# Linear attention with zero-padded values, its heads and state added in PSUM, and its denominators inverted token-major

### Which function is being tuned?

```python
q = elu(q * E**-0.5) + 1.0001;  k = elu(k) + 1.0001      # 16 heads of E = 8, chunks of C = 128
def step(carry, inp):                                     # carry: S (8x8 a head), z (8 a head)
    A = einsum('bhce,bhde->bhcd', qi, ki) * tril
    num = einsum('bhce,bhef->bhcf', qi, S) + einsum('bhcd,bhdf->bhcf', A, vi)
    den = einsum('bhce,bhe->bhc', qi, z) + A.sum(-1)
    o = num / (den[..., None] + 1e-06)
    S = S + einsum('bhce,bhcf->bhef', ki, vi);  z = z + ki.sum(2)
```

### What does the change do?

Zero-padded copies of the linear values let TensorE add the four heads of each 32-channel group and the state's share in one 128x128 PSUM region, so that one multiplication by the reciprocal remains for DVE. One denominator per token and head is computed in iteration 6 of the banded loop, inverted there, spread over 8 channels by GpSimd and transposed in iterations 7 and 8. Of the four score banks of a block DVE masks three; ScalarE copies the fourth and GpSimd masks it. Six buffers hold masked queries instead of three, and three more of these masks stand in the banded loop. Score products wait for their own bank only. The jobs `den` and `inter` are gone, and the work on the hidden layer is put at other places of the loops.

```diff
...
         sg = x1[:, :, :].rearrange("p t c -> p (t c)")[:, 0:2 * FI].rearrange("p (k n) -> p k n", k=2)
-        qfm = [w[:, 0:GH, :] for w in (x1, s0, gate)]
+        qfm = [w[:, k * GH:(k + 1) * GH, :] for k in range(2) for w in (x1, s0, gate)]
...
         lin_a = sig("lin_a", 32)
-        lin_am = sig("lin_am", 32)
-        lin_pv = sig("lin_pv", 32)
+        lin_am = sig("lin_masked_by_vector", 24)
+        lin_raw = sig("lin_copied", T)
+        lin_own = sig("lin_masked_by_gpsimd", T)
+        lin_padded = sig("lin_values_padded", T)
+        lin_pv = sig("lin_pv", T)
+        den_full = sig("denominators_filled", 1)
+        den_out = sig("denominators_read", 1)
+        den_rec = sig("denominators_inverted", 1)
+        den_wide = sig("denominators_spread", 1)
+        rdl_full = sig("lin_rden_transposed", 2)
+        rdl_out = sig("lin_rdenT_ready", 2)
         lin_out = sig("lin_out", T)
...
                         pool.wait_ge(*feat(b, 2))
-                    if n >= 3:
-                        pool.wait_ge(*lin_a(b, 4 * (n - 2)))
-                    pool.tensor_tensor(qfm[n % 3], qf[:, n * P:(n + 1) * P].unsqueeze(1).broadcast_to([P, GH, P]),
+                    if n >= 6:
+                        pool.wait_ge(*lin_a(b, 4 * (n - 5)))
+                    pool.tensor_tensor(qfm[n % 6], qf[:, n * P:(n + 1) * P].unsqueeze(1).broadcast_to([P, GH, P]),
                                        gmask.unsqueeze(2).broadcast_to([P, GH, P]), ALU.mult)\
...
+                def lin_values(n):
+                    if n < 5:
+                        pool.wait_ge(*win_pv(b, T - 1 if n < 2 else T))
+                    else:
+                        pool.wait_ge(*lin_pv(b, n - 4))
+                    pool.tensor_copy(pad_heads(lin_pad[n % 5]), val[:, n, C:2 * C].rearrange("p (h e) -> p h e", e=E0))\
+                        .then_inc(lin_padded.sem, 1)
+
+                def lin_mask(n):
+                    pool.wait_ge(*lin_raw(b, n + 1))
+                    to = am[(4 * n + 3) % 8]
+                    pool.tensor_tensor(to, to, cst[:, C_KLE:C_KLE + P].unsqueeze(1).broadcast_to([P, GH, P]), ALU.mult)\
+                        .then_inc(lin_own.sem, 1)
+
                 for n in range(T + 1):
+                    if n == T - 1:
+                        pool.wait_ge(*den_rec(b, 1))
+                        pool.tensor_copy(lin_rd, z1[:, P:2 * P].rearrange("p (t h) -> p t h", h=H0).unsqueeze(3)
+                                         .broadcast_to([P, T, H0, E0])).then_inc(den_wide.sem, 1)
                     if n < T:
                             win_mask(u)
-                    if n in (2, 3, 4):
+                    if 2 <= n < T:
                         mask_queries(n - 2)
                         state_sums()
-                for n in range(3, T):
-                    mask_queries(n)
+                for n in range(5):
+                    lin_values(n)
+                for n in range(T):
+                    lin_mask(n)
+                    if n < 2:
+                        mask_queries(n + 6)
+                    if n + 5 < T:
+                        lin_values(n + 5)
                 rstd(b, 2, hst[:, 4, :], hst[:, 3, :])
...
                         win_rdenT(n - 1)
+                    if n in (T - 1, T):
+                        act.wait_ge(*rdl_full(b, n - T + 2))
+                        act.activation(rdenT[:, (n - T + 1) * 512:(n - T + 2) * 512], bank(6), ACT.Copy)\
+                           .then_inc(rdl_out.sem, 1)
                     if n in (2, 3):
...
                         win_exps(4 * n + 2)
-                full("inter")
-                act.activation(interT[:, P:L], jflat("inter")[:, P:L], ACT.Copy).then_inc(by_a.sem, 1)
...
-                                         accum_out=hst[:, 2, t:t + 1])
+                def lin_copy(n):
+                    act.wait_ge(*lin_a(b, 4 * n + 4))
+                    if n >= 2:
+                        act.wait_ge(*lin_pv(b, n - 1))
+                    elif n == 0:
+                        act.wait_ge(*win_pv(b, T))
+                    act.activation(am[(4 * n + 3) % 8].rearrange("p j r -> p (j r)"), bank(3), ACT.Copy)\
+                       .then_inc(lin_raw.sem, 1)
+
+                for n in range(T):
+                    lin_copy(n)
+                    for t in range(2 * n, min(2 * n + 2, T)):
+                        act.wait_ge(*fc_full(b, t + 1))
+                        act.activation(hid[:, t, :], bank(4 + t % 2), ACT.Gelu, accum_out=hst[:, 0, t:t + 1])\
+                           .then_inc(fc_gelu.sem, 1)
+                    if n == 5:
+                        act.wait_ge(*hid_mean(b, 1))
+                    if n >= 5:
+                        for t in range(3 * (n - 5), min(3 * (n - 4), T)):
+                            ins = act.activation(h_sq[t], hid[:, t, :], ACT.Square, bias=hst[:, 1, t:t + 1],
+                                                 accum_out=hst[:, 2, t:t + 1])
                 ins.then_inc(hid_sq.sem, 1)
...
                         kv_evac(n - 4)
+                    if n == 6:
+                        dve.wait_ge(*den_full(b, 1))
+                        dve.tensor_scalar(z1[:, 0:P], bank(6)[:, 0:P], 1e-6, None, ALU.add).then_inc(den_out.sem, 1)
                     if n < T:
...
                            .then_inc(scan_out.sem, 1)
-
-                def pick(n):
...
-                    dve.tensor_tensor(am[s % 8][:, :, :], bank(s % 4).rearrange("p (j r) -> p j r", j=GH),
+                    if n == 6:
+                        dve.wait_ge(*den_out(b, 1))
+                        dve.reciprocal(z1[:, P:2 * P], z1[:, 0:P]).then_inc(den_rec.sem, 1)
+
+                def lin_evac(n, g):
+                    dve.wait_ge(*lin_a(b, 4 * n + g + 1))
+                    if n >= 2:
+                        dve.wait_ge(*lin_pv(b, n - 1))
+                    elif n == 0:
+                        dve.wait_ge(*win_pv(b, T))
+                    dve.tensor_tensor(am[(4 * n + g) % 8], bank(g).rearrange("p (j r) -> p j r", j=GH),
                                       bcm(cst[:, C_KLE:C_KLE + P], GH), ALU.mult).then_inc(lin_am.sem, 1)
-                def lin_extract(n):
+                def lin_norm(n):
                     at = slice(n * P, (n + 1) * P)
-                    dve.wait_ge(*lin_pv(b, 4 * n + 4))
-                    link(dve.tensor_reduce(red[:, :], pick(n), X, ALU.add))
-                    src = red
+                    dve.wait_ge(*lin_pv(b, n + 1))
+                    if n == 0:
+                        dve.wait_ge(*rdl_out(b, 2))
+                    dve.tensor_tensor(linT[:, at], bank(6 + n % 2)[:, 0:P], rdenT[:, at], ALU.mult).then_inc(lin_out.sem, 1)
+
+                for n in range(T + 1):
+                    if n < T:
+                        for g in range(3):
+                            lin_evac(n, g)
                     if n:
-                        link(dve.tensor_tensor(red2[:, :], red[:, :], interT[:, at], ALU.add))
-                        src = red2
...
-                    if s == 18:
+                        lin_norm(n - 1)
+                    if n == 2:
+                        dve.wait_ge(wstage_in, 16 * 6)
+                        fp4_scales(link, 0, xn[:, :, :], wdn_rest[:, :].unsqueeze(1))
+                    if n == 5:
                         dve.wait_ge(*fc_gelu(b, T))
                            .then_inc(hid_mean.sem, 1)
-                    if s == 14:
-                        dve.wait_ge(wstage_in, 16 * 6)
...
-                                          ALU.add, ALU.mult).then_inc(hid_norm.sem, 1)
+                dve.wait_ge(*hid_sq(b, 1))
+                dve.tensor_scalar(hst[:, 3, :], hst[:, 2, :], 1.0 / FF, LN_EPS, ALU.mult, ALU.add)\
+                   .then_inc(stat_in.sem, 1)
+                dve.wait_ge(*rstd_out(b, 3))
+                for t in range(T):
+                    dve.tensor_scalar(hid[:, t, :], hid[:, t, :], hst[:, 1, t:t + 1], hst[:, 4, t:t + 1],
+                                      ALU.add, ALU.mult).then_inc(hid_norm.sem, 1)
...
                         pe.wait_ge(*kv_out(b, n - 3))
+                    elif u % 4 == 0 and n == 6:
+                        pe.wait_ge(*den_out(b, 1))
+                    elif u % 4 == 0 and n == 7:
+                        pe.wait_ge(*rdl_out(b, 1))
                     elif u % 4 == 0:
...
                     pe.wait_ge(*win_rdT(b, n))
-                    if n in (2, 3):
+                    if n == 6:
+                        pe.wait_ge(*den_in(b, 1))
+                        heads = cst[:, C_BLK:C_BLK + P].rearrange("p (h e) -> p h e", e=E0)[:, :, 0]
+                        for t in range(T):
+                            ins = mm(bank(6)[:, t * H0:(t + 1) * H0], z2[:, t * P:(t + 1) * P], heads)
+                        ins.then_inc(den_full.sem, 1)
+                    elif n in (T - 1, T):
+                        pe.wait_ge(*den_wide(b, 1))
```

(90 more changed lines are left out.)

### What does the profiler show before the change?

The page is one execution under the profiler, slowest core; times in us unless marked ns, Lnnn a source line. Parts: engine busy times, 40 slices in busy tenths (PEclk is TensorE's granted clock), DMA queues, the critical chain, the costliest instruction groups (busy, mean ns, idle before and its releaser), DMA issues.

```text
span 489.7 us, 6668 instructions; the slowest of 8 cores (476.4 to 489.7 us)
## 1 busy us (share of the span) xinstructions
PE 374.4 (76%) x2475; PEld 242.6 (50%) x2475; DVE 290.1 (59%) x426; ACT 218.4 (45%) x602; POOL 232.0 (47%) x164
## 2 busy tenths in 40 slices
PE   0298778878878675463888366889999899999895
PEld 0147556666655121011676344556666467666564
DVE  1537785556761756868485724665757774676532
ACT  1354666644651311400733105565656754665621
POOL 3470454544862110010479489759400499299500
PEclk9999566655866966656989859989999999999998
DMA  7403000000000000000000000000000000000000
GB/s 211 117 0 109 23 1 1 3 1 1 1 1 1 0 1 0 0 1 0 1 0 1 0 1 2 0 0 1 1 0 1 2 0 2 2 1 0 1 2 21
DMA packets 3824, 6.30 MB, mean 13 GB/s; under 512 B 528, under 2 KB 2896, under 8 KB 3536
## 3 DMA queue, kind: packets, MB, share of 16 engines
q1 hardware_dynamic: 3216, 4.67, 3.4%
q10 hardware_dynamic: 576, 1.20, 0.8%
HBM read 5.61 MB, written 0.26 MB: 12 GB/s over the span
## 4 chain that ended last, share of the span: by engine, by line
PE 62%; DVE 21%; ACT 7%; issue 4%; POOL 3%; DMA 2%; DVEq 0%; POOLq 0%; ACTq 0%
PE pair L1330 48%; PE pair L1633 7%; PE pair L1425 4%; DVE probs L1134 2%; DMA xs<-x 2%; DVE red L1140 2%; POOL st L519 1%; ACT probs L823 1%; DVE probs L1082 1%; DVE tmp L957 1%; PE pair L1351 1%; DVE pair L1068 1%; DVE probs L1126 1%; POOL probs L569 1%; DVE work L1160 1%
## 5 line engine op out<-in xcount | busy, mean ns | idle before, releaser
L1222 DVE TENSOR_REDUCE nm<-pair 128x1 f32<-128x1024 f32 (+3 forms) x64 | 49.7, 818 | 25.6 <-PE pair L1330 25.5
L736 ACT ACTIVATE probs<-pair,nmx 128x128 f32<-128x128 f32 x128 | 45.2, 384 | 13.2 <-DVE nmx L1075 12.9
L643 POOL TENSOR_SCALAR fp_w<-fp_a 128x704 f32<-128x704 f32 (+2 forms) x20 | 43.2, 2159 | 1.8
L627 POOL TENSOR_TENSOR fp_a<-fp_a,qsc 128x704 f32<-128x704 f32 (+2 forms) x4 | 5.9, 1486 | 76.1 <-DVE qsc L981 36.8
L1425 PE MATMUL pair<-cst,probs 128*128 128x128 f32 x128 | 29.0, 368 | 5.9 <-DVE probs L1082 3.4
L569 POOL TENSOR_TENSOR probs<-probs,cst 128x512 f32<-128x512 f32 x17 | 21.5, 1269 | 25.3 <-ACT probs L727 20.8
L1134 DVE TENSOR_TENSOR probs<-pair,cst 128x512 f32<-128x512 f32 x32 | 20.9, 673 | 16.0 <-PE pair L1330 16.0
L823 ACT ACTIVATE probs<-pair,nm 128x1024 f32<-128x1024 f32 (+3 forms) x32 | 25.1, 791 | 11.2 <-DVE nm L1222 11.1
L823 ACT ACTIVATE pb<-pair,nm 128x1024 f32<-128x1024 f32 (+3 forms) x32 | 25.1, 793 | 10.0 <-DVE nm L1222 10.0
L736 ACT ACTIVATION_READ_ACCUMULATOR probs<-pair,nmx 128x1 f32 x128 | 28.6, 224 | 0.0
L1330 PE MATMUL pair<-kT_hi,qT_hi 64*128 64x512 f32 (+1 forms) x96 | 20.7, 426 | 8.0 <-ACT pb L823 3.6
(11 more groups left out here) (282 smaller groups left out, 1018.2 us busy)
## 6 DMA issues: line engine op xcount, KB each, us to landing
wts<-wtab SPq DMA_DIRECT2D x1, 1216.0 KB, 14.0
hw<-head_w SPq DMA_DIRECT2D x1, 1024.0 KB, 6.7
cst<-ctab ACTq DMA_DIRECT2D x1, 523.0 KB, 14.2
xs<-x SPq DMA_DIRECT2D x1, 512.0 KB, 9.0
wv<-wv_t SPq DMA_DIRECT2D x1, 512.0 KB, 4.3
wo<-wo_t SPq DMA_DIRECT2D x2, 256.0 KB, 5.2
wts<-wtab ACTq DMA_DIRECT2D x1, 384.0 KB, 14.3
row<-rtab ACTq DMA_DIRECT2D x1, 256.0 KB, 14.5
```

The lines of the kernel that those rows point to most:

```text
L643: flink(pool.tensor_scalar((fz0 if n == 3 else fz1)[:, 0:size], fa_, op, None, ALU.is_gt))
L736: ins = act.activation(pr[u % 3][:, j, :], S[:, j, P:2 * P], ACT.Exp, bias=nmx[:, u % 4, j:j + 1], accum_out=den[:, u // 4 % 2, h:h + 1])
L1222: dve.tensor_reduce(nm1[:, i % 2, h, j:j + 1], scores_of(j, h), X, ALU.max, negate=True).then_inc(s_max, 1)
```

### How long did it take before?

| | us |
|---|---|
| median of 3 executions (range) | 489.11 (487.30 to 491.58) |
| profiled execution, its own time | 491.48 |
| its span, slowest core (core 1, clock 0.844) | 489.7 |
| spans of the other cores (clock 0.869 to 0.872) | 476.4 to 483.0 |
| busy on core 1: TensorE / DVE / ScalarE / GpSimd | 374.4 / 290.1 / 218.4 / 232.0 |
| shares of the chain that ended last: TensorE / DVE / ScalarE / GpSimd | 62% / 21% / 7% / 3% |
| last window products end, denominator product begins | 154.25 |
| linear loop's first score product begins | 158.48 |
| output projection begins | 230.35 |

### What was expected?

The prediction took a chain, not an engine, to bound the kernel where the change acts. Saving 38 us there, less 5 us charged for the banded loop, gave 33 net of 489, so 456 us, range 444 to 469.

### Faster or slower?

Run time went down by 8.4%.

| | before | after |
|---|---|---|
| median (range), us | 489.7 (487.3 to 491.6) | 448.4 (448.2 to 448.7) |
| ratio, 95% interval | | 0.916 (0.912 to 0.920) |
| span of the slowest core | 489.7 (core 1) | 446.5 (core 3) |
| first reciprocal transposition of the banded loop to first linear score product | 97.1 | 97.4 |
| linear loop: first score product to output projection | 71.9 | 30.6 |

Core 1 of before ran part of the loop at the lower clock longer than its neighbours: on core 2 the linear loop took 65.9 us. The change saved 41 us, nearly all of it in this loop.

A forecast was written before the change was run, and what follows sets the result against it.

The forecast's parts named there:

- Its mechanism: Last window product to output projections: bound by a chain; with DVE's work removed, TensorE becomes the limit, almost continuously busy.
- The step that was mis-sized: Last window product to output projections, 76.1 us before: predicted 38 us, so 38 saved, range 26 to 47.
- a mixed clock: Same stretch: TensorE partly at the lower and partly at the upper clock, 38 us expected.
- the lower level: Same stretch at the lower clock: four blocks of 8.1 us, four of 4.3, given as 50 us.
- the first masks: Same stretch: 2 us for masks, named as part of the 50 us at the lower clock.
- The estimate for the upper level: Same stretch at the upper clock: half the lower clock's time, about 29 us allowing the relay through copy and mask.
- the charge: Banded loop: denominators, their transposes and evictions in three iterations, 1 to 2 us each, plus GpSimd's work; 5 us in all.
- The hidden layer's end: Squares, variance and eight normalisations of the hidden layer may now end last, costing 0 to 3 us.
- The case against: Clock stays low, banded loop loses over 6 us per last iteration, linear loop relays at 8 us a block: 496 us; slower 0.02.
- the relay through ScalarE and GpSimd: Linear loop, in the way to a slower time: copy and mask through these engines take 8 us a block as before.

### Why was the prediction right, and where its size was off?

The prediction gave 456 us (444 to 469), 33 us saved. Measured were 448.4 us, 41 saved (ratio 0.916, 0.912 to 0.920). Its mechanism came as told: with DVE's work out of the linear loop, TensorE sets the pace there and its clock rises. The size of the gain in that loop was set too low.

**The main cause.** The change took DVE's work out of a loop in which TensorE and DVE alternated: DVE was busy 49.3 us in the linear loop before and 19.9 after, and the loop fell from 71.9 to 30.6 us on the slowest core. Four kernels show how much is work and how much is waiting: 489.7 us before; 472.3 with only the score products waiting by bank and the head selection behind the last eviction; 454.0 with everything changed except these waits and this order; 448.4 with both. So what else the change did is worth 36 us by itself and 24 on top of the waits; the waits and the order are worth 17 by themselves and 6 on top of the rest. With the old work and the new waits DVE ran without a gap in a late block, at 5.5 us; with the new work and the old waits TensorE only waited 1.06 us a block. A late block was 7.8 us before and is 2.5 to 3.1 now.

**Which part of the work.** Put back on DVE alone, the head selection cost 8.4 us (456.8), the fourth mask 1.4 (449.8), the denominators nothing beyond the spread of the executions (448.6). All three together cost 14.8 (463.2), where the three alone add to 10.1. They don't add: in the changed kernel DVE is idle part of each block, so the first piece of DVE work partly fills idle time, and once DVE has none left each further piece lengthens the block by its whole length. Between 463.2 and the 472.3 of the kernel before with bank waits lie 9.1 us more, 6.2 of them in the linear loop, where DVE's busy time differs by 4.7; the rest of the 9.1 wasn't taken apart.

**The step that was mis-sized.** From the last window product to the output projection, 76.1 us before, the prediction took a mixed clock and 38 us (from 50 at the lower level and 29 at the upper). The 50 leave out the 2 us for the first masks that they name: four blocks of 8.1 us and four of 4.3 are 49.6 by themselves. Measured were 30.6 us at a granted clock of 0.99. The estimate for the upper level was near, half of 8.1 us for a block with hidden products (4.2 measured) and 29 us in all, and hedging between the levels cost 7 us. Before, TensorE ran the linear loop at 0.67 on the slowest core (0.76 on core 2), with late score products at 2.09 us a block instead of 1.14. The Trainium skill, page "TensorE: Matmul & The Clock Gate", section "What's actually happening", says that the clock has the two levels 1.2 and 2.4 GHz, depending on how busy the array has been. The traces agree with the two levels: 2.09 against 1.14 us for the same score products, and 3.78 against 1.98 us for the same hidden pair.

**How much of the gain is the clock.** A part, not the cause: at the upper clock the kernel before still took 7.3 us for a block with hidden products (core 2), against 4.2 after. On the slowest core two such blocks ran at the lower clock and took 3 us more each than on core 2 (10.3 against 7.3, 12.8 against 9.9), and four late ones lost 0.95 each in their score products: 2 x 3 + 4 x 0.95, about 10 us, is an estimate of what the clock gave there, 4 on the other cores. That the clock follows how dense TensorE's work is, is shown by coincidence only: no run changed the clock alone. With 1.06 us of waiting in each 3.6 us block it still stayed at 1.00.

**The banded loop.** The prediction charged 5 us for the denominators and query masks put into it; the wide products that left the stretch behind it were already counted in its 76.1 us. On core 3 the last two periods between its reciprocal transpositions grew from 20.7 to 26.9 us (26.0 on core 2), and the step behind them, from 8.2 to 5.4, shrank by less than the 3.8 us of the wide products that left it. Counted as the prediction did, from the first reciprocal transposition to the linear loop without the wide products, the charge was 6.4 us on core 3 and 4.6 between the slowest cores (92.8 to 97.4), so 5 was about right. What it buys is the time of the wide products behind the loop, and no more: with the denominators put back there the kernel took 448.6 us, the same within the spread of the executions. The biggest piece wasn't foreseen: eight products of only 16 columns took 3.59 us at a clock of 0.50, more than the two products of 512 columns that they replaced (2.74 at 0.72).

**The hidden layer's end.** The prediction allowed 0 to 3 us and took none in its sum. TensorE waits 1.89 us for the hidden layer's normalisations before it transposes, but from the output projection to the `mixed` product it is still 6.5 us, a little less than before (6.95, and 8.0 on the other cores, where the output projection ran at the lower clock for longer).

**What the sum left out.** Behind the `mixed` product 2.1 us went (252.4 to 250.3). 1.45 of them are one small DVE operation that now meets GpSimd at another moment (last section). Together with 45.5 saved by the end of the linear loop, 4.6 lost ahead of it and 0.5 saved at the hidden layer's end, these 2.1 us make up the 43 us between the spans of the slowest cores (489.7 to 446.5); the medians lie 41 us apart.

**The case against.** The prediction's way to 496 us was that the banded loop would lose over 6 us in each of its last iterations and that the relay through ScalarE and GpSimd would take 8 us a block. The loop lost 6.2 us in two periods together. The relay runs under TensorE's own 2.5 to 4.2 us except in the last block, where TensorE waits 1.07 us for the mask, and giving all masks back to DVE changed the time by 1.4 us.

### What carries over to other kernels?

Where two engines alternate, write down a block's work on each and the chain between them: the block costs at least the longest of the three, and an undo of one part is cheap until an engine is full. Summing heads in PSUM through zero-padded weights costs TensorE 1.08 us a block here, as much as the unpadded products (1.07), and took 1.7 us off the engine that was in the chain; GpSimd pays 0.29 us a block for the padding. Waiting by bank and putting the block's last reader behind the next evictions are two small edits that gave 17 of 41 us by themselves, and 6 where the work was already gone. Ahead of moving work into another stage, price it there: the denominators' move earned nothing.

### What did the runs show of the hardware?

Eight products of 16 columns were no cheaper, clock for clock, than products of 128. Timeline and busy time of TensorE for the 16-column products in iteration 6 of the banded loop, kernel after, core 3, then for the seven state products of 128 columns in the kernel before, core 1:

```profile
127.56 3.59 PE L1360 MATMUL pair<-cst,work 128*128 128x16 f32 x16 [0.37 <-ACT rdT_w L776]
```

```profile
127.56:131.15 3.59, 3.59 (x17) 3.55 (x17) 0.00 (x0) 0.00 (x0) 0.39 (x1) 0.50 0.00 0
```

```profile
156.83 1.73 PE L1330 MATMUL pair<-work 128*128 128x128 f32 x14
```

```profile
156.83:158.56 1.73, 1.73 (x19) 1.61 (x17) 1.23 (x1) 0.00 (x0) 0.00 (x0) 1.00 0.00 0
```

The 16-column products, sixteen records, take 0.22 us a record at a granted clock of 0.50. The 128-column ones, fourteen records, take 0.12 us a record at 1.00. The ratio of 1.8 is that of the same score products at the two levels (2.09 against 1.14 us), so eight times the columns made no difference that shows. In both stretches weight loads are busy nearly throughout (3.55 of 3.59 us, 1.61 of 1.73), and each product loads 128x128 weights of its own, which would explain it; no run took the loads away.

A DVE operation of 128x8 took 1.90 us when it began early in a GpSimd operation, 0.45 when it began late in one, and the same line took 0.17 us elsewhere in the kernel before. The kernel before, then after:

```profile
240.62 1.22 DVE L952 TENSOR_REDUCE st<-s 128x8 f32<-128x1024 f32 x1
241.65 2.10 POOL L629 TENSOR_TENSOR fp_s<-fp_s,qsc 128x1120 f32<-128x1120 f32 x1
241.88 1.90 DVE L953 TENSOR_SCALAR st<-st 128x8 f32<-128x8 f32 x1
```

```profile
199.03 2.10 POOL L661 TENSOR_TENSOR fp_s<-fp_s,qsc 128x1120 f32<-128x1120 f32 x1
199.45 1.22 DVE L997 TENSOR_REDUCE st<-s 128x8 f32<-128x1024 f32 x1
200.70 0.45 DVE L998 TENSOR_SCALAR st<-st 128x8 f32<-128x8 f32 x1
```

Before, it began 0.23 us into GpSimd's 2.10 us and ended with it; after, it began 0.43 us ahead of the end. All eight cores show both durations within 0.02 us. The Trainium skill, page "SBUF — State Buffer", section "SBUF: two separate sides", says that GpSimd shares a pair of ports with DVE operations in a 2-port mode or, in some cases, with two SBUF inputs, and that whichever starts first has the pair for its whole instruction while the other is blocked. The two TENSOR_SCALAR rows agree: both end within 0.05 us of GpSimd's; no row names the mode of a DVE operation. Not every DVE operation is held: the reduction took 1.22 us in both kernels, and after it ran wholly inside GpSimd's 2.10 us.
